# Turned maxima in the rotation of the score banks, value products in groups of two, the mean beside the values, weight pieces cast in three parts

## The diff under test

- The turned maxima of a pair leave the shared bank. They take a place of their own in the rotation of the three score banks (17 places a pair for 16), after the first two scores of the next pair but one; VectorE cuts them before that step's third maximum, and so the queries and keys no longer wait for the cut.
- The value products of a group are done with both row tiles in one slot (16 matmuls), in slots 1, 3, 4 and 7, for one tile (8 matmuls) in each slot before. ScalarE copies the sums out in slot 5 for slot 6, and the first products of the next pair come in slot 7 for slots 6 and 7.
- The value rows are made in slot 5 for slot 4, and in the same place the context means of two batches are taken in steps 0 to 7, into the free half of the shared bank; VectorE copies them out. The two projections of the mean follow in steps 9 and 11 there, for step 14 in the score banks, and the summary is stored in step 13 for step 15.
- A weight piece is cast in three parts, in slots 5, 6 and 7, each behind that slot's exponents, for one cast in slot 5.
- The order of the turned tables ahead of pair 0 changes (centroids second).

```diff
@@ -35,6 +35,11 @@
 PAIR_OF_2048 = 8415232.0 * 2.0 ** 58
 PAIR_OF_64 = 8410112.0 * 2.0 ** 18
 PIECES = 10
+PIECE_PARTS = 3
+PART_SLOTS = (5, 6, 7)
+MEAN_STEPS = NB // 2
+SUMS_SLOT = 5
+MIDDLE_STEP, SUMMARY_STEP = 9, 11
 HIGH_LOW = ((0, 0), (0, 1), (1, 0))
 UP = 64.0
...
@@ -189,18 +195,28 @@
             for k in range(-4, NB + 1):
                 step(k)
 
+        def score_bank(n, u):
+
+            return (17 * n + u + (u >= 2)) % 3
+
+        def turned_maxima(n):
+
+            return scores[0:ST * HEADS, (17 * (n + 1) + 2) % 3, 0:P]
+
         def turned_pair(k, j):
 
             return (k, j + 4) if j < 4 else (k + 1, j - 4)
 
-        def values_of(k, j):
-
-            return (k, 1 + j // 2, j % 2) if j < 6 else (k + 1, 0, j - 6)
-
-        def mean_batches(k, j):
-
-            at = 8 * (k + 2) + j - 3
-            return range(2 * at, 2 * at + 2) if k < 0 and 0 <= at < NB // 2 else range(0)
+        def values_in(k, j):
+
+            batch_group = {1: (k, 1), 3: (k, 2), 4: (k, 3), 7: (k + 1, 0)}.get(j)
+            return [batch_group + (st,) for st in range(ST)] if batch_group else []
+
+        def piece_parts(src, dst):
+
+            n = src.shape[1]
+            ends = [n * i // PIECE_PARTS for i in range(PIECE_PARTS + 1)]
+            return [(src[:, a:b], dst[:, a:b]) for a, b in zip(ends, ends[1:])]
 
         def moves_until(i):
...
@@ -303,25 +319,27 @@
                 k = n - 4
                 pe.wait_ge(s["xn"], n + 1)
                 pe.wait_ge(s[f"ctx_in{n // CHUNK_B}"], 16)
-                if on(k + 1):
-                    pe.wait_ge(s["max_cut"], 2 * (k + 1) + 2)
+                if on(k - 1):
+                    pe.wait_ge(s["x1"], k)
+                elif k == 0:
+                    pe.wait_ge(s["v_done"], 1)
                 elif n > 0:
                     pe.wait_ge(s["part_low"], 2 * n)
-                if on(k - 1):
-                    pe.wait_ge(s["x1"], k)
                 pe.matmul(shared[:, 0, :], w_qkv[:, 0, :], xn[:, n % 2, :], start=True, stop=True)
                 pe.matmul(shared[:, 1, :], w_qkv[:, 1, :], context[:, n, :], start=True, stop=True).then_inc(s["qk_mm"], 1)
 
             def score_waits(n, j):
                 if j == 0:
                     pe.wait_ge(s["stack_in"], 80 * (n + 1))
-                if 16 * n + 2 * j >= 2:
+                if j == 1:
+                    pe.wait_ge(s["max_done"], 16 * n + 2)
+                elif 16 * n + 2 * j >= 2:
                     pe.wait_ge(s["max_done"], 16 * n + 2 * j - 1)
 
             def score(n, u, tt):
                 g, r = divmod(u, 4)
                 rows_of = slice(32 * r, 32 * r + MASK_ROW + 1)
-                mm = pe.matmul(scores[:, (16 * n + u) % 3, tt * D:(tt + 1) * D], stack[rows_of, n % RING, 0, g, tt * P:(tt + 1) * P],
+                mm = pe.matmul(scores[:, score_bank(n, u), tt * D:(tt + 1) * D], stack[rows_of, n % RING, 0, g, tt * P:(tt + 1) * P],
                                stack[rows_of, n % RING, 1, g, :], start=True, stop=True)
                 if tt == ST - 1:
...
@@ -363,9 +381,7 @@
                     pe.wait_ge(s["exp"], 16 * n + 4 * g + 4)
                     if g == 0:
                         pe.wait_ge(s["v_done"], n + 1)
-                    if n == 0:
-                        pe.wait_ge(s["mean_t"], 1)
-                    elif g == 0:
+                    if g == 0 and n > 0:
                         pe.wait_ge(s["sums_evac"], n)
                 for r in range(4):
                     at = 32 * (8 * gh + 2 * r + gp) + (0 if gp else 16)
@@ -377,29 +393,48 @@
 
             def maxima(n):
                 pe.wait_ge(s["max_done"], 16 * n + 16)
-                if n >= 2:
-                    pe.wait_ge(s["normed"], 2 * (n - 1))
-                elif n == 1:
-                    pe.wait_ge(s["v_done"], 1)
-                else:
-                    pe.wait_ge(s["part_low"], 6)
-                pe.transpose(shared[0:ST * HEADS, 0, 0:P], neg_max[:, n % 2, :], t["ident"][:]).then_inc(s["max_turned"], 1)
+                pe.transpose(turned_maxima(n), neg_max[:, n % 2, :], t["ident"][:]).then_inc(s["max_turned"], 1)
 
             def value_rows(n):
                 if n + 3 <= LAST:
                     pe.wait_ge(s["part_low"], 2 * (n + 3) + 2)
                 else:
-                    pe.wait_ge(s["max_cut"], 2 * n + 2)
                     pe.wait_ge(s["x1"], n - 1)
+                mean_products(n - 1)
                 for st in range(ST):
                     mm = pe.matmul(shared[:, 0, st * P:(st + 1) * P], context[:, n, st * P:(st + 1) * P], w_qkv[:, 2, :], start=True, stop=True)
                 mm.then_inc(s["v_mm"], 1)
+
+            def mean_products(k):
+
+                if 0 <= k < MEAN_STEPS:
+                    if k == 0:
+                        pe.wait_ge(s["weight"], 2)
+                    for e in range(2):
+                        b = 2 * k + e
+                        pe.wait_ge(s[f"ctx_in{b // CHUNK_B}"], 16)
+                        for c in range(C):
+                            pe.matmul(two_means[:, c, e:e + 1], context[:, b, c * P:(c + 1) * P], weight[:], start=True, stop=True)
+                if k == MIDDLE_STEP:
+                    pe.wait_ge(s["mean_t"], MEAN_STEPS)
+                    pe.wait_ge(s["proj_bias_in"], 32)
+                    pe.wait_ge(s["factors"], 2)
+                    for e in range(C):
+                        out = shared[:, 1, e * NB:(e + 1) * NB]
+                        for c in range(C):
+                            pe.matmul(out, proj_cols[:, 0, c, e * P:(e + 1) * P], mean_t[:, c, :], start=(c == 0), stop=False)
+                        pe.matmul(out, biases[:, 0, e * P:(e + 1) * P], factors[:, 0, :], start=False, stop=True)
+                if k == SUMMARY_STEP:
+                    pe.wait_ge(s["mean_t"], MEAN_STEPS + 1)
+                    for c in range(C):
+                        pe.matmul(shared[0:NB, 1, :], middle_t[:, c, :], proj_cols[:, 1, c, :], start=(c == 0), stop=False)
+                    pe.matmul(shared[0:NB, 1, :], factors[:, 1, :], biases[:, 1, :], start=False, stop=True)
 
             def turn_sums(n):
                 pe.wait_ge(s["sums_evac"], n + 1)
                 if n < LAST:
                     pe.wait_ge(s["v_done"], n + 2)
-                if n + 4 > LAST:
+                else:
                     pe.wait_ge(s["x1"], n)
                 for tt in range(ST):
                     for gh in range(2):
...
                             mm = pe.transpose(turned_c[:, c, :], rows[0:EXPERTS, TABLE_K, c::C], t["ident"][0:EXPERTS, 0:EXPERTS])
                         mm.then_inc(s["table_turned"], 1)
-                if k == LAST - 1 and j == 1:
-                    pe.wait_ge(s["max_done"], 16 * NB)
-                    pe.wait_ge(s["proj_bias_in"], 32)
-                    pe.wait_ge(s["factors"], 2)
-                    pe.wait_ge(s["mean_t"], 1)
-                    for e in range(C):
-                        out = scores[:, 0, e * NB:(e + 1) * NB]
-                        for c in range(C):
-                            pe.matmul(out, proj_cols[:, 0, c, e * P:(e + 1) * P], mean_t[:, c, :], start=(c == 0), stop=False)
-                        mm = pe.matmul(out, biases[:, 0, e * P:(e + 1) * P], factors[:, 0, :], start=False, stop=True)
-                    mm.then_inc(s["mean_mm"], 1)
-                if k == LAST - 1 and j == 4:
-                    pe.wait_ge(s["mean_t"], 2)
-                    for c in range(C):
-                        pe.matmul(scores[0:NB, 1, 0:D], middle_t[:, c, :], proj_cols[:, 1, c, :], start=(c == 0), stop=False)
-                    pe.matmul(scores[0:NB, 1, 0:D], factors[:, 1, :], biases[:, 1, :], start=False, stop=True).then_inc(s["mean_mm"], 1)
 
             pe.wait_ge(s["ident"], 2)
...
@@ -481,21 +490,20 @@
             def step(k):
                 for j in range(8):
                     pairs(k, j)
-                    n, g, st = values_of(k, j)
-                    if on(n):
-                        values(n, g, st)
                     if j == 0:
                         if on(k - 1):
                             turn_back(k - 1)
                         if on(k + 1):
                             maxima(k + 1)
+                    for n, g, st in values_in(k, j):
+                        if on(n):
+                            values(n, g, st)
                     if j == 2 and on(k + 4):
                         queries_keys(k + 4)
-                    if j == 4 and on(k + 1):
+                    if j == 5 and on(k + 1):
                         value_rows(k + 1)
                     if j == 6 and on(k):
                         turn_sums(k)
-                    context_means(mean_batches(k, j))
                     late(k, j)
 
             steps(step)
...
                     act.wait_ge(s["turned"], n)
-                act.activation(out_sums[:].rearrange("p g t -> p (g t)"), means, ACT.Copy).then_inc(s["sums_evac"], 1)
```

(73 more changed lines are left out.)

2 lines of the change are left out of this document (removed).

## The program it belongs to

```python
def _L0_xattn_ref(target, source, target_mask, source_mask, Wq, bq, Wk, bk, Wv, bv):
    q = einsum('oc,bct->bot', Wq, target) + bq[None, :, None]
    k = einsum('oc,bcs->bos', Wk, source) + bk[None, :, None]
    v = einsum('oc,bcs->bos', Wv, source) + bv[None, :, None]
    ...
    dot = einsum('bhdt,bhds->bhts', q, k) / math.sqrt(HEAD_DIM)
    mask = target_mask[:, :, :, None] * source_mask[:, :, None, :]
    dot = mask * dot - (1.0 - mask) * NEG
    amap = softmax(dot, axis=-1) * mask
    out = einsum('bhts,bhds->bhdt', amap, v)
    ...
x = x + xattn(layernorm(x), ctx_2048, mask, mask, Wq, bq, Wk, bk, Wv, bv)
x = x + ffn(layernorm(x), ...)     # 16 routed experts, 2 shared ones
# second layer: mean over time of W_out(scan(W_in ctx)) is added to x, which needs a
# weighted mean of ctx per batch; then layernorm and a gated MLP with key-routed experts
```

## The kernel as it stood

| | us |
|---|---|
| median of 3 runs | 835.54 (835.44 to 838.13) |
| profiled execution, its own time | 840.26 |
| span of the profiled execution | 838.4 |
| TensorE busy | 715.5 (85%) |
| VectorE busy | 553.3 (66%) |
| ScalarE busy | 448.7 (54%) |
| GpSimd busy | 305.5 (36%) |
| mean granted clock of TensorE | 0.934 |

### One profiled run, no edit

How to read it: one execution, slowest core, us unless ns; L and a number is a source line. 1 busy time by engine, 2 the same in 40 slices (tenths; PEclk the granted TensorE clock), 3 DMA queues, 4 the chain that set the end, 5 groups by cost and what they waited for, 6 DMA issues and landing times.

```text
span 838.4 us, 14807 instructions
## 1 busy us (share of the span) xinstructions
PE 715.5 (85%) x5653; PEld 412.8 (49%) x5653; DVE 553.3 (66%) x1182; ACT 448.7 (54%) x788; POOL 305.5 (36%) x232
## 2 busy tenths in 40 slices
PE   3888665776778796999999999989999897899996
PEld 1553222222222232576676666666665564566654
DVE  4768686687868732754469748955975854665645
ACT  2136677777756554775585657556553423234231
POOL 3000643646330001454358436744752412123120
PEclk9999898888969766899999999999999999999999
DMA  4722232422321001200100100010000000000000
GB/s 142 218 59 77 75 95 88 115 77 75 95 82 42 17 2 52 108 2 1 45 1 1 46 1 1 2 45 1 1 2 2 0 1 26 1 26 1 26 1 26
DMA packets 38925, 35.11 MB, mean 42 GB/s; under 512 B 6180, under 2 KB 34376, under 8 KB 38728
## 3 DMA queue, kind: packets, MB, share of 16 engines
q1 hardware_dynamic: 38856, 34.17, 13.4%
HBM read 25.49 MB, written 8.68 MB: 41 GB/s over the span
## 4 chain that ended last, share of the span: by engine, by line
PE 42%; DVE 12%; ACT 3%; issue 3%; POOL 0%; DVEq 0%; ACTq 0%; POOLq 0%
PE ps_o L1138 11%; PE ps_h L1119 11%; PE ps_h L1180 6%; PE ps_o L1194 3%; PE ps_turn L1180 2%; PE ps_o L1221 2%; PE ps_turn L1206 2%; DVE act_h L1550 2%; PE ps_side L1153 1%; DVE w L1676 1%; DVE mix_stats L1562 1%; PE ps_turn L1213 1%; ACT w L1387 1%; DVE y L1588 1%; DVE x L1592 1%
## 5 line engine op out<-in xcount | busy, mean ns | idle before, releaser
L653 DVE TENSOR_REDUCE neg_max<-scores 128x2 f32<-128x512 f32 x256 | 164.3, 679 | 64.8 <-PE scores L324 63.6
L539 ACT ACTIVATE probs<-scores_t 128x512 f32<-128x512 f32 x256 | 140.2, 597 | 88.8 <-PE scores_t L340 85.7
L1808 POOL TENSOR_TENSOR hidden<-act_h,hidden 128x512 f16<-128x512 f32 (+1 forms) x100 | 119.9, 1199 | 127.4 <-ACT hidden L1354 127.1
L1138 PE MATMUL ps_o<-w,hidden 128*128 128x256 f16 x1056 | 131.6, 273 | 0.0
L372 PE MATMUL sums<-probs,v_wide 128*32 128x256 f32 x1024 | 101.5, 476 | 32.7 <-ACT out_sums L546 30.9
L1119 PE MATMUL ps_h<-x_t,w 128*128 128x512 f16 x528 | 128.4, 379 | 0.0
L1550 DVE TENSOR_TENSOR act_h<-act_h,gates 128x512 f32<-128x512 f32 x88 | 71.8, 816 | 73.4 <-ACT act_h L1343 71.5
L1138 PEld LDWEIGHTS ps_o<-w,hidden 128*128 128x128 f16 x1056 | 103.1, 98 | 25.0
L1343 ACT ACTIVATE act_h<-ps_h,b 128x512 f32<-128x512 f32 x88 | 60.8, 690 | 86.6 <-PE ps_h L1119 85.8
L324 PE MATMUL scores<-stack 25*128 25x256 f16 x512 | 60.4, 318 | 38.4 <-DVE neg_max L653 20.2
L1814 POOL TENSOR_TENSOR hidden<-act_h,hidden 128x512 f16<-128x512 f32 x32 | 38.6, 1205 | 145.1 <-ACT hidden L1375 145.1
(11 more groups left out here) (209 smaller groups left out, 1094.8 us busy)
## 6 DMA issues: line engine op xcount, KB each, us to landing
parts_room<-part SPq DMA_DIRECT2D x48, 128.0 KB, 2.0
stack<-parts_room SPq DMA_DIRECT2D x64, 96.0 KB
stage<-in_L_ffn_routed_w_dram SPq DMA_DIRECT2D x8, 704.0 KB, 4.6
x<-in_x_dram SPq DMA_DIRECT2D x4, 512.0 KB, 7.0
context<-in_ctx_dram SPq DMA_DIRECT2D x4, 512.0 KB, 6.9
summary<-summary_room SPq DMA_DIRECT2D x1, 2048.0 KB, 7.5
out_dram<-x SPq DMA_DIRECT2D x8, 256.0 KB, 2.2
stage<-in_L_ffn_gate_w_dram SPq DMA_DIRECT2D x4, 256.0 KB, 3.2
```

The source lines that it names most:

```text
L539: act.activation(probs[:, (4 * n + g) % 3, r], scores_t[:, (16 * n + u) % 3, :].rearrange("p (s t) -> p s t", s=ST), ACT.Exp, scale=HD ** ...
L653: dve.tensor_reduce(neg_max[:, n % 2, at:at + ST], scores[:, (16 * n + u) % 3, :].rearrange("p (s t) -> p s t", s=ST), AX.X, ALU.max, nega ...
L1138: mm = pe.matmul(ps_o[:, q // 2, q % 2, :], hidden[0:rows, n % BUFS, a, q * P:(q + 1) * P], rhs, start=(i == 0 and k == 0 and q % 2 == 0), ...
L1808: pool.tensor_tensor(hidden[0:rows, n % BUFS, 1], act_h[0:rows, n % BUFS], hidden[0:rows, n % BUFS, 0], ALU.subtract).then_inc(s["h_low"], 1)
```

## On the chip

Change in run time: -3.4%.

The changed kernel takes 805.43 us (805.03 to 812.68, 4 runs) against 835.49 for the kernel before: 30 us less, ratio 0.966 with a 95% interval of 0.959 to 0.973. The forecast was 816 us, between 805 and 829. The time lies at the very edge of the range, and the gain is 30 us where 20 were forecast.

What follows compares the result with a forecast made beforehand. The prediction took value products' wait for ScalarE's sums copy behind the weight cast as the bound in pairs with pieces. Gains of 21 and 1 us less about 2 made 20 off 835.5: 816 us, between 805 and 829.

Steps and rivals of the forecast that it cites:

- a wait, not an engine, fills the pairs in which ScalarE casts a weight piece: Pairs with pieces: value products wait 3.89 us for the sums copy behind a 3.43 us cast; 30.9 us over the stage.
- a pair with a piece falls to 15.1 us, 21 us over ten: Pairs with pieces: early copy and cut cast remove the 3.9 us wait; 2.1 us less a pair, 21 over ten.
- a part of the slow clock going with the wait: Pairs with pieces: part of the slow clock behind the 3.9 us wait goes too; no separate size given.
- 16 products in a row hold up the scores, so denser slots lose time: Four slots a pair: 16 products, 1.3 us, delay the next scores; in three VectorE has other work.
- the other pairs and the tail give 1 us: Pairs outside the ten with pieces, and the shorter tail: 1 us more gained.
- the denser start and the mean lose 2 us: Start and end pairs: denser through doubled value products and the mean, losing about 2 us.
- taking the turned maxima out of the shared bank frees the score ring from a wait and gives a few tenths: Score ring: freed from the wait on the shared bank, giving a few tenths.
- The other side: Pairs with pieces: late GpSimd subtraction stalls ScalarE's scaling and exponents; with doubled products near 842 us; slower given 0.04.

## Afterwards

### Why the forecast had the direction right and the size a third too small

**What made the kernel faster.** The grouping of the value products and the cast in thirds. Grouping means that both row tiles of a group of value products are done in one slot, 16 products in a row, in the slots where TensorE has little else to do, with ScalarE's copy of the sums a slot earlier, ahead of the weight cast. Put into the kernel before by themselves, without the mean and the rotation of the turned maxima, grouping and thirds gave 808.65 us, ratio 0.971 (0.964 to 0.978), that is about 25 of the 30 us. The rest is smaller than the intervals. Three causes lie in that. ScalarE's copy of the sums no longer stands behind a weight cast: with the copy moved, and only the products around it, the kernel took 1.2% less (823.1 us). TensorE's slots carry even work: with the whole grouping the ratio was 0.978, another 1.0%; the split between these two is rough, as the kernel with the early copy has a slot fuller than any before. And the exponents no longer stand behind a whole cast: the thirds added 0.7% on top. That last step is within the intervals, but the traces bear it out: the ten pairs took 155.1 for 161.6 us, VectorE's longest wait for scores fell from 4.9 to 2.4 us, and in the two other kernels to which the thirds were added the ten pairs fell as well, by 11.6 and 6.3 us.

**Step: a wait, not an engine, fills the pairs in which ScalarE casts a weight piece. Right.** Value products waited 27.9 us for the copy in these ten pairs, and in the changed kernel none waited for it. The stretch fell from 174.3 to 160.8 us with 133 us of VectorE's work in both.

**Step: a pair with a piece falls to 15.1 us, 21 us over ten. Too large.** It fell from 17.4 to 16.1 us, 13.5 over ten (15.6 us and 18.3 in the kernel without the rotation). The forecast took the wait as gone with the copy moved and the cast cut. The queue behind the cast stayed. With the copy early and the cast whole, the exponents stood behind 3.43 us of cast, the scores waited 4.46 us for them, and VectorE 4.05: almost the stall of before, 4.98, in another place. The reason is in the program: the scores of one pair and the turned scores of another are issued together, so a late exponent holds up the maxima. The thirds cut VectorE's wait to 0.99 us in one such step of the changed kernel, and scores still waited 11.3 us for exponents in the ten pairs. What is left lies with the long casts: the four pairs with casts of 3.9 us in sum took 16.6 to 18.1 us, the four with casts of 1.8 to 2.0 us 14.2 to 15.8. The forecast also counted on a part of the slow clock going with the wait. It did not: the mean clock of the ten pairs was 0.83 after and 0.87 before. In the changed kernel's step the 16 products ran 1.94 us, behind a wait of only 0.80 us, and in a pair without a piece, at a granted clock of 1.00, 1.07 us. These are the two levels of 1.2 and 2.4 GHz. The Trainium skill, "TensorE: Matmul & The Clock Gate", Part 1, has the clock at 1.2 GHz when TensorE was idle and at 2.4 when it was busy; the trace of the kernel before agrees, with 8 products at 1.08 us behind the idle 3.89 us and at 0.64 us elsewhere. Why the clock was low behind 0.80 us in the changed kernel stays open.

**Step: 16 products in a row hold up the scores, so denser slots lose time. Wrong in sign.** The forecast counted what the doubled products add in four slots, and not what they take out of the other four. The grouping leaves value products out of the slots in which TensorE has transposes, queries and keys or value rows to do. Before, VectorE waited behind such slots: in the twelfth and thirteenth pair, which have no piece, it waited 6.5 us for scores, 5.1 of them behind value products that came together with the turned sums or the value rows, and 2.2 us with the grouping alone. The two pairs fell from 31.4 to 27.3 us, with 24.7 of VectorE's work in them. Part of it is the clock, 0.76 in the one and 0.88 in the other; the runs don't part the two. And 16 in a row take 1.07 us, not twice 0.64.

**Step: the other pairs and the tail give 1 us. Too small.** The last five pairs took 71.4 for 76.7 us, and 66.4 with the grouping and thirds alone. The lowest clocks lie here: in the last of these stretches it was 0.52 in the profiled execution of the changed kernel and 0.91 in that of the kernel without the thirds, and these two kernels, which differ there only in how the tenth piece is cast, took 71.4 and 62.2 us, so this term moves by up to 9 us from one execution to another. Still, all seven kernels that have the early copy or the moved mean took 62.2 to 71.4 us, and the two that have neither 76.7 and 77.5.

**Step: the denser start and the mean lose 2 us. Wrong in sign.** The start was bound by TensorE, which did eight mean matmuls, 1.87 us together, in each slot between scores. From 36 to 43 us it was busy for all 7.00 us in the kernel before and for 3.56 in the changed one, with four score matmuls taking 0.60 us in both. Without the mean the first copy of the sums came 5.8 us earlier (67.6 for 73.4 us, grouping and thirds in both). Part of such a difference can be chance: the kernel before and the one with the thirds alone run the same program up to their first copy and reached it at 75.2 and 71.3 us; the latter did some of the mean products at the fast level, eight in 1.05 for 1.87 us. But with the early copy the three kernels that keep the mean in the start took 73.3 to 73.8 us and the three that move it 65.7 to 67.6. In the whole change 8.6 us came off the start, some 1.4 to 1.9 of them only because the copy that ends it stands a slot earlier. In the ten pairs the mean products cost 0.9 us where their slot has no value products; moved alone into a slot that has them, they cost 7.6 us and the kernel took 1.006 (1.001 to 1.012) of the time of before. With the grouping and the thirds the moved mean took another 1.0% off, with overlapping intervals. So the mean shows a gain only together with the grouping, and the forecast, which took the parts one by one, could not see it.

**Step: taking the turned maxima out of the shared bank frees the score ring from a wait and gives a few tenths. Not seen.** With the turned maxima put back into the shared bank the kernel took 0.960 (0.951 to 0.970) of the time of before, with their place among the score banks 0.966 (0.959 to 0.973).

**The other side, GpSimd late with each piece and the time near 842 us. Did not come.** ScalarE waited for the scaling 4.2 us in 4 places over ten pairs, 2.1 in 2 before. All four places are in the pairs with long casts, ahead of exponents, so a little of what is left there is of this kind.

In the two traces the 27.5 us between the spans are 8.6 at the start, 13.5 in the pairs with pieces and 5.3 in the last five; the forecast had a loss of 2, then 21 and 1. One term too large by 7.5 us was outweighed by two that it had at a loss of 2 and a gain of 1, so it is partly luck that the time still fell inside the range, at its edge: had the 21 us come as well, the time would have lain some 7 us below it.

### What to carry to other kernels

When one engine's queue holds a long job of no urgency, ask for everything that stands behind it and what waits for that, not only for the wait that the profile names: taking away the named wait gave 1.2%, and the job then held up the next thing in the queue, with TensorE waiting 4.46 us for it. Cut such a job, and put the urgent work first. And where one engine paces a ring of banks, count the other engine's work slot by slot: the same work spread unevenly, or put into the slot that is already full, can cost much more. The same mean products cost the ten pairs 0.9 us in one slot and 7.6 in another. A part that is worth nothing by itself may be worth up to a per cent once the slots are even.

### What the runs showed of the hardware

A cast of 128x1408 from f32 to f16 on ScalarE took 3.43 us for the pieces read with a stride of 22 elements and 1.38 us for those read in a row; the thirds took 1.23 to 1.40 and 0.60 to 0.70 us. So three parts cost 0.4 to 0.7 us more in sum than the whole. That the stride is the reason was not tried by itself.

Sixteen f32 value products of 256 columns, in groups of four that write different rows of the bank, took 1.07 us in a row and eight 0.64 us, at full clock: joining two rows saved about 0.2 us. At the slow clock the two took 1.94 and 1.08 us.

Eight f32 products of one column each, with a 128x128 stationary side, took 1.87 us in the start of the kernel before. In the kernel with the thirds alone they took 1.05 us where four score matmuls beside them took 0.39 us, and 1.87 where those took 0.60.

In the start the granted clock of a profile and the lengths of the matmuls can disagree: in the kernel before the clock stood at 1.00 for the first 75 us, and eight value products took 1.08 us at 67.7 us and 0.64 us at 70.5 us. There the lengths tell the level.
